# First mixture of experts: down-products with tokens as rows, gates as columns

## The diff under test

The down-product takes a 128-token slice of `HID` as the stationary operand and `W2` as the moving one: four products of 128 columns in each step for the one of 512, and the result has tokens as rows. The gate is then a column (one value on each partition), and VectorE makes gate * down + X straight into `X`, in four instructions of 128 columns for each expert. The broadcasts, their copies, `ACC`, its transposition and the addition into `X` go. The biases come by one product of the transposed gates (8 rows) with the matrix of b2, and are added to `X` after the second expert. The last expert's result lies in two PSUM banks, so that VectorE begins with two sequences while TensorE ends the other two; the statistics of the next attention are taken there. The load of rows becomes two, and b2 gets a small load of its own ahead of the split weights.

```diff
# ScalarE, m1
-                            copy(CWT[:, :], bank(3, 0, T, 2 * E1), "m1_cwt")
-                        for k in range(E1):
-                            if (e, c) == (max(k, 2), min(k + 1, 3)):
-                                act.wait_ge(sem["m1_cb_ps"], v("m1_cb_ps", k + 1))
-                                if k >= 4:
-                                    act.wait_ge(sem["m1_t"], v("m1_t", k - 3))
-                                copy(CBC[:, k % 4, :], bank(1 + k % 3), "m1_cbc")
+                            copy(CWT, bank(3, 0, T, E1), "m1_cwt")
# VectorE, m1
-                        link(dve.tensor_tensor(SMALL[:, 12], SMALL[:, 11], SMALL[:, 9], ALU.add), 19)
-                        link(dve.tensor_copy(CWH, SMALL[:, 12]), 20)
...
+                        link(dve.tensor_tensor(GATES, SMALL[:, 11], SMALL[:, 9], ALU.add), 19)
...
-                        after("dn_ps", 4 * e + 4)
-                        after("cbc", e + 1)
-                        if e >= 2:
-                            after("acc", e - 1)
-                        dst = ACC[:, :, :].rearrange("p b n -> p (b n)") if e == 0 else YT[:, :]
-                        dve.scalar_tensor_tensor(dst, bank((4, 0)[e % 2]), vec("b2", e), CBC[:, e % 4, :],
-                                                 ALU.add, ALU.mult).then_inc(sem["m1_t"], 1)
-                        if e:
-                            after("t", e + 1)
-                            dve.tensor_tensor(ACC..., ACC..., YT[:, :], ALU.add).then_inc(sem["m1_acc"], 1)
-                    if s == M1N - 1:
-                        low_piece(last_pieces()[0])
-                        after("y_ps")
-                        after("xx")
-                        dve.tensor_tensor(x[:, :, :], bank4(5), x[:, :, :], ALU.add).then_inc(sem["m1_done"], 1)
+                        if e == E1 - 1:
+                            low_piece(last_pieces()[0])
+                        if e == 0:
+                            after("xx")
+                        else:
+                            after("acc", e if e < 3 else e + 1)
+                        if e == 2:
+                            after("b2_ps")
+                            dve.tensor_tensor(x[:, :, :], bank4(2), x[:, :, :], ALU.add).then_inc(sem["m1_acc"], 1)
+                            after("acc", 3)
+                        if e < E1 - 1:
+                            after("dn_ps", 4 * e + 4)
+                            for b in range(NB):
+                                last = dve.scalar_tensor_tensor(x[:, b, :], bank((4, 0)[e % 2], N * b, N * b + N), GATES[:, b, e:e + 1],
+                                                                x[:, b, :], ALU.mult, ALU.add)
+                            last.then_inc(sem["m1_acc"], 1)
+                        else:
+                            for h in range(2):
+                                after("dn_ps", 4 * e + 4 + h)
+                                for b in (2 * h, 2 * h + 1):
+                                    dve.scalar_tensor_tensor(x[:, b, :], bank((0, 3)[h], N * b, N * b + N), GATES[:, b, e:e + 1],
+                                                             x[:, b, :], ALU.mult, ALU.add).then_inc(sem["m1_done"], 1)
+                                for b in (2 * h, 2 * h + 1):
+                                    after("done", b + 1)
+                                    last = dve.bn_stats(AST[:, b, :], x[:, b, :])
+                            last.then_inc(sem["at_mv"], 1)
# TensorE, attention and m1
-                warm(4, 14)
+                warm(1 if stage == "a2" else 4, 14)
...
-                            mm(bank((4, 0)[(e - 1) % 2]), W2[:, e - 1, c, :], HID[:, c, :], start=(c == 0),
-                               stop=(c == 3)).then_inc(sem["m1_dn_ps"], 1)
+                            for h in range(2):
+                                k = (0, 3)[h] if e == E1 else (4, 0)[(e - 1) % 2]
+                                for b in (2 * h, 2 * h + 1):
+                                    last = mm(bank(k, N * b, N * b + N), HID[:, c, N * b:N * b + N], W2[:, e - 1, c, :], ...)
+                                if h or (e, c) == (E1, 3):
+                                    last.then_inc(sem["m1_dn_ps"], 1)
...
-                        for k in range(E1):
-                            if (e, c) == (max(k, 2), min(k + 1, 3)):
-                                if k >= 3:
-                                    after("cbc", k - 2)
-                                mm(bank(1 + k % 3), SEL[:, k:k + 1].to_broadcast([2 * E1, 128]), CWT[:, :], start=True,
-                                   stop=True).then_inc(sem["m1_cb_ps"], 1)
-                    if s == M1N - 2:
-                        after("acc", E1 - 1)
-                        flip(5, ACC).then_inc(sem["m1_y_ps"], 1)
+                            pe.wait_ge(loaded["half"], 16)
+                            for b in range(NB):
+                                last = mm(bank(2, N * b, N * b + N), CWT[:, N * b:N * b + N], B2R, start=True, stop=True)
+                            last.then_inc(sem["m1_b2_ps"], 1)
# SyncE
-            load("rows", ROW[:, :])
+            sp.dma_start(ROW[:, 0:BROADCAST * D], t["rows"][:, 0:BROADCAST * D]).then_inc(loaded["rows"], 16)
+            sp.dma_start(ROW[:, BROADCAST * D:], t["rows"][:, tail:tail + 2]).then_inc(loaded["rows"], 16)
...
             sp.wait_ge(sem["a1_done"], 1)
+            sp.dma_start(B2R, b2).then_inc(loaded["half"], 16)
```

More of the change, by code:

```diff
@@ L71 @@
 ROWS = ("L0_xattn_bq", "L0_xattn_bk", "L0_xattn_bv", "L0_xattn_bp", "L2_xattn_bo", "L3_xattn_bv", "L3_xattn_bo")
+BROADCAST = len(ROWS)
+ROWS += ("L1_ffn_b2",)
 PER = {}
@@ L88 @@
 per("my", xn=NB)
-per("m1", xx=1, xn_ps=1, xht=2, xlo=1, sc_ps=1, top=22, e2=1, cw_ps=1, cwt=1, cb_ps=E1, cbc=E1, ring=4 * E1,
-    up_ps=4 * E1, dn_ps=4 * E1, t=E1, acc=E1 - 1, y_ps=1, done=1)
+per("m1", xx=1, xn_ps=1, xht=2, xlo=1, sc_ps=1, top=19, e2=1, cw_ps=1, cwt=1, b2_ps=1, ring=4 * E1,
+    up_ps=4 * E1, dn_ps=4 * E1 + 1, acc=E1, done=NB)
 per("m2", xpt=1, lt_ps=8, ex=8, rz=8, ed=8, pd_ps=8, pd=8, sl_ps=8, sl=8,
@@ L129 @@
 M3LAG = 3
-M1N = 11 + 4 * (E1 + 1) + 2
+M1N = 11 + 4 * (E1 + 1)
 M2X = 17
@@ L153, in build @@
         sem = semaphores("", PER)
-        loaded = semaphores("loaded_", ("x", "ct", "early", "rows", "c", "keep", "mid", "tiny", "mask", "late", "select",
+        loaded = semaphores("loaded_", ("x", "ct", "early", "rows", "c", "keep", "mid", "tiny", "mask", "late", "select", "half",
                                         "w1", "w2", "bounce0", "bounce1"))
@@ L187, in build @@
         LAT = sb("LAT", [128, N_LATE])
[L188 to L191, removed]
+        ROW = sb("ROW", [128, BROADCAST * D + 2])
+        BC = ROW[:, 0:BROADCAST * D].rearrange("p (k d) -> p k d", d=D)
+        GATE = ROW[:, BROADCAST * D:BROADCAST * D + 1]
+        SCALE2 = ROW[:, BROADCAST * D + 1:BROADCAST * D + 2]
         BQ0, BK0, BV0, BP0, BO2, BV3, BO3 = range(7)
@@ L217, in build @@
         ONE = sb("ONE", [128, 128])
-        SEL = sb("SEL", [2 * E1, E1], F16)
         SELH = sb("SELH", [128, H], BF16)
@@ L277, in build @@
         MHT = sb("MHT", [128, NB, D])
-        CWT = sb("CWT", [2 * E1, T], F16)
         MF = sb("MF", [128, 2, NB])
@@ L285, in ma @@
             return part(MA, at, n, shape)
-        CBC = ma(0, 2048, 4, T)
+        CWT = ma(0, 512)[0:E1]
+        B2R = WPJ[0:E1, 3, :]
+        GATES = SMALL[:, 12]
         HID = ma(4480, 2048, 4, T)
-        YT = aa(0, 512)
-        ACC = ma(6656, 512, NB, N)
         SLS = ma(0, 4096).bitcast(F16).rearrange("p (e a n) -> p e a n", e=E2, a=2)
@@ L307, in build @@
         MXH = SM4[:, 1, :].bitcast(BF16)[:, 0:NB]
-        CWF = SMALL[:, 0:2].rearrange("p a b e -> p (a b e)").rearrange("p (b a) -> p b a", b=NB)
-        CWH = SMALL[:, 2:3].rearrange("p a b e -> p (a b e)").bitcast(F16)[:, 0:NB * E1].rearrange("p (b a) -> p b a", b=NB)
         NM2 = sb("NM2", [128, 8, NB])
@@ L416, in _ @@
             rstd(a1, "a1", 0)
-            pool.wait_ge(loaded["rows"], 16)
+            pool.wait_ge(loaded["rows"], 32)
             pool.wait_ge(sem["a1_xn"], NB)
@@ L902, in a1 @@
                 norm(v, "a1", 0, x)
-                dve.wait_ge(loaded["rows"], 16)
+                dve.wait_ge(loaded["rows"], 32)
                 kq = QK[0:S2, 1, :, :]
@@ L1011, in a1 @@
                 dve.tensor_copy(IDB[:, :], IDN)
-                dve.tensor_copy(SEL[:, :], vec("sel", 0, E1)[0:2 * E1])
                 dve.tensor_reduce(NEGL[:, :], IDN.rearrange("p (g a h) -> p a g h", g=4, a=2)[:, 1, :, :], AX.XY, ALU.max, negate=True)
@@ L1065, in after @@
                     dve.wait_ge(sem["at_" + name], v("at_" + name, k))
-                dve.wait_ge(sem[prev], 1)
-                stats(v, "at", 0, x)
+                if prev:
+                    dve.wait_ge(sem[prev], 1)
+                stats(v, "at", 0, x, begun=prev is None)
                 if stage == "a2":
@@ L1194, in m1 @@
```

(40 more changed lines are left out.)

## What the kernel has to compute

```python
def _L1_ffn_ref(x, Wg, gamma, beta, W1, b1, W2, b2):     # E, K, D, F = 8, 2, 128, 512
    xf = x.reshape(-1, D)
    w, idx = jax.lax.top_k(xf @ Wg, K)
    w = jax.nn.softmax(w, axis=-1)
    xhat = (xf - mu) * jax.lax.rsqrt(var + EPS)
    normed = xhat[None] * gamma[:, None, :] + beta[:, None, :]
    h = jax.nn.relu(jnp.einsum('end,edf->enf', normed, W1) + b1[:, None, :])
    out = jnp.einsum('enf,efd->end', h, W2) + b2[:, None, :] + xf[None]
    cw = jnp.sum(w[..., None] * jax.nn.one_hot(idx, E), axis=1)
    return jnp.einsum('ne,end->nd', cw, out)
...
x = x + _L1_ffn_ref(_layernorm(x), ...)
```

## The kernel as it stood

| | |
|---|---|
| Time, median of 3 runs | 349.34 us (349.27 to 353.03) |
| Span of the profiled execution, slowest core (its cores: 342.8 to 347.1) | 347.1 us |
| PE busy | 292.5 us (84%), 2222 products |
| DVE busy | 209.7 us (60%) |
| ACT busy | 195.5 us (56%) |
| POOL busy | 127.7 us (37%) |
| Shares of the chain that ended last | PE 52%, DVE 20%, ACT 13%, issue 6%, POOL 4%, DMA 4% |
| Most of the chain, by line | L1753 (down-products of `m1`) 5% |

### Profiler output for the unedited kernel

How to read it: one execution, slowest core, us unless ns; L and a number is a source line. 1 busy time by engine, 2 the same in 40 slices (tenths; PEclk the granted TensorE clock), 3 DMA queues, 4 the chain that set the end, 5 groups by cost and what they waited for, 6 DMA issues and landing times.

```text
span 347.1 us, 5915 instructions; the slowest of 8 cores (342.8 to 347.1 us)
## 1 busy us (share of the span) xinstructions
PE 292.5 (84%) x2222; PEld 184.6 (53%) x2222; DVE 209.7 (60%) x515; ACT 195.5 (56%) x415; POOL 127.7 (37%) x133
## 2 busy tenths in 40 slices
PE   2978698779999996989877978699987779799993
PEld 2745255434343342536743754588974458555663
DVE  2497854474768766566547872333324574658996
ACT  2221232736969881466717968687871488245652
POOL 3406184071000001137423753454542058036563
PEclk9985689999999999999569999999999855589999
DMA  7991000051256640000000000000000000000000
GB/s 231 324 333 55 1 0 1 2 165 77 72 182 216 222 157 2 0 3 2 2 1 0 2 1 2 0 2 0 2 2 2 0 2 2 2 0 2 0 4 32
DMA packets 3364, 18.26 MB, mean 53 GB/s; under 512 B 639, under 2 KB 895, under 8 KB 1799
## 3 DMA queue, kind: packets, MB, share of 16 engines
q1 hardware_dynamic: 3191, 17.63, 15.2%
q10 hardware_dynamic: 144, 0.25, 0.2%
HBM read 17.61 MB, written 0.26 MB: 51 GB/s over the span
## 4 chain that ended last, share of the span: by engine, by line
PE 52%; DVE 20%; ACT 13%; issue 6%; POOL 4%; DMA 4%; SPq 0%; DVEq 0%; ACTq 0%; POOLq 0%
PE PS L1753 5%; PE PS L1376 3%; ACT MA L787 3%; DVE MA L1099 2%; DMA AA<-in_split 2%; PE PS L1882 2%; PE PS L1879 2%; PE PS L1878 2%; PE PS L1380 2%; POOL MA L470 2%; PE PS L1382 2%; PE PS L1381 2%; PE PS L1866 2%; PE PS L1643 2%; DMA EAR<-in_early 2%
## 5 line engine op out<-in xcount | busy, mean ns | idle before, releaser
L404 POOL TENSOR_TENSOR ARS<-AVE,EXPO 128x4 f32<-128x4 f32 x8 | 8.5, 1062 | 78.7 <-DVE AVE L872 78.7
L500 POOL TENSOR_TENSOR MA<-MA 120x1024 f16<-120x1024 f32 x12 | 26.2, 2188 | 28.1 <-ACT MA L691 28.0
L1753 PE MATMUL PS<-MA,W 128*128 128x512 f32 x64 | 32.3, 594 | 0.0
L1099 DVE TENSOR_REDUCE MA<-PS 128x4 f32<-128x480 f32 x32 | 19.5, 652 | 9.8 <-PE PS L1609 9.7
L714 ACT ACTIVATE MA<-PS,B1P 128x512 f32<-128x512 f32 x32 | 22.0, 686 | 5.4 <-PE PS L1747 3.3
L543 POOL TENSOR_TENSOR MA<-MA 128x512 f16<-128x512 f32 x16 | 18.5, 1159 | 16.5 <-ACT MA L829 16.5
L1376 PE MATMUL PS<-SELX 128*128 128x512 f16 x78 | 23.1, 436 | 1.3 <-ACT SET L641 1.3
L554 ACT ACTIVATE MA<-PS 128x512 f32<-128x512 f32 (+3 forms) x37 | 16.2, 456 | 13.8 <-PE PS L1592 7.4
L554 ACT ACTIVATE ANT<-PS 128x256 f32<-128x256 f32 (+2 forms) x15 | 6.4, 427 | 30.8 <-PE PS L1566 13.4
L685 ACT ACTIVATE MA<-PS 120x1024 f32<-120x1024 f32 x16 | 16.4, 1026 | 6.6 <-PE PS L1643 6.4
L1237 DVE SCALAR_TENSOR_TENSOR MA<-PS,BUS,MA 128x256 f32<-128x256 f32 x16 | 7.7, 484 | 18.4 <-ACT MA L764 18.4
(11 more groups left out here) (377 smaller groups left out, 929.1 us busy)
## 6 DMA issues: line engine op xcount, KB each, us to landing
AA<-in_split SPq DMA_DIRECT2D x9, 1024.0 KB, 5.0
W<-in_w SPq DMA_DIRECT2D x2, 2048.0 KB, 19.1
MA<-in_mid SPq DMA_DIRECT2D x1, 1216.0 KB, 9.6
SELX<-in_select SPq DMA_DIRECT2D x1, 512.0 KB, 17.1
ROW<-in_rows SPq DMA_DIRECT2D x1, 449.0 KB, 6.5
EAR<-in_early SPq DMA_DIRECT2D x1, 384.0 KB, 5.4
X<-in_x SPq DMA_DIRECT2D x1, 256.0 KB, 3.9
LAT<-in_late SPq DMA_DIRECT2D x1, 256.0 KB, 17.1
```

The source lines that it names most:

```text
L500: pool.tensor_tensor(ETL[u % 3][0:S2], ET[u % 2][0:S2], ETH[u % 3][0:S2], ALU.subtract).then_inc(sem["at_etl"], 1)
L1099: dve.tensor_reduce(MX[:, b, NK * j:NK * j + NK], bank(n % 2 + (6 if (b, r) == (0, 1) else 0), 0, NK * S2).rearrange("p (h k) -> p h k", h ...
L1753: mm(bank((4, 0)[(e - 1) % 2]), W2[:, e - 1, c, :], HID[:, c, :], start=(c == 0), stop=(c == 3)).then_inc(sem["m1_dn_ps"], 1)
```

## Measured

The edit saved 1.6% of the run time.

| | before | after |
|---|---|---|
| Time, median of 4 runs each | 351.1 us (349.27 to 353.03) | 345.5 us (344.44 to 346.27) |
| Ratio | | 0.9844, 95% interval 0.9802 to 0.9885 |
| Profiled execution, its time | | 345.78 us |
| Its span, slowest core | 347.1 us | 344.0 us |
| Mixture stretch, cores without a wait for a transfer | 60.69 us (6 of 8) | 57.16 us (7 of 8) |

Of the runs of before three were measured ahead of the change and one beside it. The kernel is 1.6% faster, by 5.5 us (4.0 to 6.9 by the interval). The mixture stretch runs from the start of VectorE's f16 difference of the normalised tokens to the start of its first normalisation for the next attention. It has the advantage over the time that it agrees on cores without a wait for a transfer within 0.02 us.

A forecast was written before the change was run, and what follows sets the result against it. TensorE was taken to bound the mixture, ScalarE close behind. Savings 2.1 + 2.8 - 1.6 + 0.8 - 0.5 = 3.6 us, taken as 4.2, gave 345.1 us, between 342.0 and 348.6.

The forecast's parts named there:

- TensorE bounds the mixture: First mixture's steady stretch: TensorE sets the pace, down-products 1.51 us apart, 1.92 with a broadcast; ScalarE close behind.
- Broadcasts worth 2.8 us instead of 3.3: Mixture: removing eight broadcasts at 0.41 us saves 2.8 us, not 3.3; early ones count about half, a transfer holding ScalarE.
- 0.8 us more from earlier transfers and a lighter ScalarE: Mixture: without eight copies on ScalarE, VectorE releases the next transfer sooner, saving another 0.8 us.
- The turn costs at most 1.6 us: Down-products: eight weight loads for two cost at most 0.05 us in each of 32 steps, 1.6 us back.
- The way to a slower kernel: Down-products: loads do not hide between f16 products, steps take 1.15 us instead of 0.86, costing 9 us; kernel ends at 353 us.
- 0.5 us for the product of the biases and its addition: Mixture: the product of the biases and its addition cost about 0.5 us, once.
- The tail gains 2.1 us: Behind the last down-product, to the end of the statistics: 3.82 us becomes about 1.7, saving 2.1 us entirely on the path.
- The sum of the terms was 3.6 us, raised to 4.2: Whole kernel: terms sum to 3.6 us saved, taken as 4.2 because 0.05 us a step is an upper bound.

## Review

### Why the prediction was right in its range and wrong in some of its terms

The kernel is faster because TensorE, which sets the mixture's pace, no longer makes eight broadcast products that cost it 0.42 us each, and because a transposition and an addition no longer stand between the last product and the next attention. The mixture stretch, from the start of the mixture to the first normalised tokens of the next attention, fell from 60.69 to 57.16 us. The account: broadcasts -3.4 us (eight in the kernel before, each 1.93 us for its step instead of 1.51), tail -2.30 us, the turned products +1.04 us, the product of the biases +1.18 us; that is -3.5 us, as measured. The prediction was 345.1 us and the median 345.5 us, 1.6% below before.

With eight products of 16 rows put back alone at the places of the broadcasts, the window from first to last down-product grew from 47.80 to 51.06 us, by 3.26 us. The 0.2 us that are missing lie in the first of them, which there stands behind the product of the biases and makes its step 2.95 us long (93.85 - 90.90) instead of 2.73 (89.97 - 87.24 on core 0 of the changed kernel), 0.22 us more. That run, core 5:

```profile
90.90 1.05 PE L1755 MATMUL PS<-W,MA 128*128 128x128 f32 x8
91.88 1.15 PE L1770 MATMUL PS<-WPJ,MA 8*128 8x128 f32 x8
92.88 0.38 PE L1774 MATMUL PS<-SELX 16*128 16x512 f16 x1
...
93.85 1.05 PE L1755 MATMUL PS<-W,MA 128*128 128x128 f32 x8
```

- TensorE bounds the mixture: right. It was busy for 49.00 of 49.00 us before and for 47.80 of 47.80 us after, at a granted clock of 1.00. The chain that ended last in the trace of before goes through ScalarE, VectorE and a transfer in the early part of the stage. On that core, the slowest, TensorE idled 0.50 us behind it, and first to last down-product took 49.78 us; on six of the eight cores it took 49.03 us, without such a wait.
- Broadcasts worth 2.8 us instead of 3.3, because early in the stage a transfer was thought to hold ScalarE: this step failed. All eight cost TensorE their full price, the early ones too. On core 0 of before, early in the stage, a step with a broadcast took 1.93 us (92.42 - 90.49) and the next, without one, 1.51:

```profile
90.49 1.02 PE L1753 MATMUL PS<-MA,W 128*128 128x512 f32 x2
91.45 0.39 PE L1767 MATMUL PS<-CWT,SEL 16*128 16x512 f16 x1
...
92.42 1.02 PE L1753 MATMUL PS<-MA,W 128*128 128x512 f32 x2
...
93.93 1.02 PE L1753 MATMUL PS<-MA,W 128*128 128x512 f32 x2
```

- 0.8 us more from earlier transfers and a lighter ScalarE: this step failed too. With ScalarE's eight copies (4.7 us) and VectorE's waits for them put back alone, the stretch was 57.19 us instead of 57.16. ScalarE was busy for 43 of 49 us and still off the path. Waits for a transfer do cost a core 0.4 to 1.1 us, but they came on two of eight cores before and one of eight after, too few to say that the change removed them. The broadcasts gave 0.6 us more than reckoned and this term 0.8 us less, so the two errors nearly cancelled, by luck.
- The turn costs at most 1.6 us: right as a bound, 1.04 us measured. With the down-products of seven experts turned back the stretch was 0.91 us shorter, 0.033 us for each of their 28 steps. The eight weight loads of a step hide behind its products: 0.89 us for eight products of 128 columns against 0.86 us for two of 512. The way to a slower kernel, 1.15 us a step, did not come. The Trainium skill, "TensorE: Matmul & The Clock Gate", section "Step-by-step: what each phase is for", says that loads are pulled ahead of running products when the row groups do not conflict or when they go to the background weight buffer. This trace agrees that they run ahead, with loads of 1.08 us beside eight products that added 0.03 us to a step; which of the two it was, it does not show.
- 0.5 us for the product of the biases and its addition: mis-sized, 1.18 us for the product alone. It has a stationary operand of 8 rows; the chain of after, core 4, shows it and the up-product behind it, which also waits 0.10 us:

```profile
91.39 1.08 PE PS L1770 x8
92.47 0.32 PE PS L1742
92.79 0.21 PE PS L1743
```

- The tail gains 2.1 us: right, 2.30 us. With the last expert in one bank and the statistics behind it the tail was 4.14 us instead of 3.69; with the transposition and addition too it was 5.57 us. So 0.45 us is the second bank, 1.43 us the transposition and the addition, and the last 0.42 us lies between the tail rebuilt so and that of before, where two operations on 512 columns, one behind the other (1.53 us from the first to the transposition), stood for four of 128 (1.18 us): 0.35 us of it.
- The sum of the terms was 3.6 us, raised to 4.2 because the turn's price was an upper bound, as it was by 0.6 us. The stretch gives 3.5 us: against 4.2 the broadcasts gave 0.6 and the tail 0.2 us more, the lighter ScalarE 0.8 us less, and the biases cost 0.7 us more. That 345.1 and 345.5 us lie so close is luck: the 4.2 us were taken off 349.34 us, the median of the three runs known then, and the four runs of before now lie at 349.27, 349.34, 352.86 and 353.03 us, none near their median of 351.1.
- The time fell by 5.5 us, 4.0 to 6.9 by the interval, so 0.5 us at least lies outside the stretch. It is in no part of the traces that I can name: from the span's start to the mixture a core took 75.0 us before and 75.5 us after, from the next attention to the end 209.2 and 209.6 us, as means of eight cores of one execution each, and the slowest core's span fell by 3.1 us. With the broadcasts put back, where the stretch is only 0.26 us shorter than before, the time was lower by 2.3 us (0.9 to 3.6), a surplus of about 2 us as in the changed kernel. With ScalarE's copies put back it was lower by 2.4 us (-0.1 to 4.9, three runs) for a stretch 3.5 us shorter, which shows no surplus and does not exclude one. What makes it stays open.

### What to carry to other kernels

Where one engine is busy without a gap, price a change by that engine's own time alone: here another engine, busy for seven eighths of the window, cost the path 0.03 us when 4.7 us of work was put back on it. Turning a product so that the scale becomes a column is worth its extra weight loads when those are as tall as the products they run beside (0.03 us a step here), and it takes broadcasts, copies and a final transposition with it. A product with a short stationary operand among tall ones is to be counted with its load and the next one's.

### What the runs showed of the hardware that was not expected

A product with a stationary operand of 16 rows among products of 128 rows took 0.41 us of TensorE's time for 512 f16 columns, as a mean of eight; the same columns with 128 rows took 0.21 us. The load itself is not longer, 0.09 us against 0.10 us; but neither it nor the load behind it ran beside a product. The Trainium skill, "TensorE: Matmul & The Clock Gate", section "LDWEIGHTS (loading the stationary operand)", says that a load's time goes by its columns and not its rows, which the 0.09 and 0.10 us bear out.

Loads of 128 rows did run beside products of 128 rows, each starting with the product ahead of it (both at 121.21 us with the 128-row products put in). The Trainium skill, "TensorE: Matmul & The Clock Gate", section "The mechanism", says in its list of what overlaps that a load overlaps running products only where its row group (the strips of 32 rows of the array that it uses) differs, while a sentence ahead of the list allows a load into the background weight buffer too. Here the row groups are the same and the loads did overlap; where the list and the measurement differ, the measurement decides.

The 8-row f32 product of the biases shows the same as the 16-row one: 1.08 us for eight products of 128 columns, where eight with 128 rows took 0.89 us. Between the two short operands it does not show: with the 16-row products put back, the load of the first, right behind the 8-row product, started at 92.77 us, 0.11 us ahead of its own product (core 5), and that product cost 0.22 us. So in these traces the loads stand open where a 128-row operand and a short one meet, in either order. Why they do is not shown.
